# One PSUM bank for preparing and output work in attention, three for plain scores, output normalised on GpSimd

**Profiler page.** One profiled execution on the slowest core, in us unless ns is written; L12 is line 12 of the kernel. 1 busy time (PEld: TensorE's weight loads), 2 busy tenths in 40 slices (PEclk: granted clock), 3 DMA queues, 4 the chain that ended last, 5 costly groups with the idle time before them and its releaser, 6 DMA issues.

```text
span 1183.9 us, 28269 instructions
## 1 busy us (share of the span) xinstructions
PE 1091.3 (92%) x8392; PEld 608.8 (51%) x8392; DVE 999.5 (84%) x1931; ACT 874.6 (74%) x1629; POOL 585.3 (49%) x573
## 2 busy tenths in 40 slices
PE   4489999499999967999999999999999999999997
PEld 2267788378888843333444444444444444444332
DVE  6779976378888866899999999999999999999992
ACT  4355666377777741888888888888888888888886
POOL 0477777333333322274474474474474474474732
PEclk9589999799999985899999999999999999999999
DMA  7033453456666623232332332332332332332420
GB/s 236 32 116 130 163 183 110 133 161 185 183 178 184 186 69 71 47 73 64 83 74 60 84 72 58 85 72 58 85 71 58 85 70 59 86 67 63 106 49 26
DMA packets 111244, 117.67 MB, mean 99 GB/s; under 512 B 11600, under 2 KB 77520, under 8 KB 111184
## 3 DMA queue, kind: packets, MB, share of 16 engines
q1 hardware_dynamic: 102992, 100.14, 33.1%
q0 software_dynamic: 8192, 16.79, 4.7%
HBM read 47.68 MB, written 30.93 MB: 66 GB/s over the span
## 4 chain that ended last, share of the span: by engine, by line
PE 51%; DVE 4%; issue 3%; ACT 3%; POOL 2%; DMA 1%; POOLq 0%; SPq 0%; ACTq 0%; DVEq 0%
PE ps_out L517 20%; PE ps_t L504 20%; PE ps_s L495 4%; DVE maxima L687 3%; PE ps_t L468 1%; ACT probs L647 1%; PE ps_s L468 1%; PE ps_t L486 1%; PE ps_s L526 1%; PE ps_t L487 1%; PE ps_t L488 1%; ACT oT L628 1%; POOL routed L367 1%; DMA q_stack<-q_terms 0%; POOL xaT_lo L398 0%
## 5 line engine op out<-in xcount | busy, mean ns | idle before, releaser
L687 DVE TENSOR_REDUCE maxima<-ps_s 128x1 f32<-128x512 f32 x1024 | 632.9, 678 | 49.7 <-PE ps_s L495 43.9
L647 ACT ACTIVATE probs<-ps_t 128x512 f32<-128x512 f32 x1024 | 543.5, 598 | 62.3 <-PE ps_t L504 58.4
L517 PE MATMUL ps_out<-probs,v_one 128*18 128x256 f32 x4096 | 322.3, 387 | 10.9 <-ACT oT L628 6.6
L504 PE MATMUL ps_t<-q_stack,k_stack 32*128 32x512 f32 x1024 | 308.5, 498 | 0.9 <-ACT probs L647 0.9
L495 PE MATMUL ps_s<-k_stack,q_stack 32*128 32x512 f32 x1024 | 294.2, 504 | 6.9 <-DMA q_stack<-q_terms 5.6
L504 PEld LDWEIGHTS ps_t<-q_stack,k_stack 32*128 32x128 f32 x1024 | 132.5, 182 | 203.5 <-ACT probs L647 83.9
L1142 POOL DMA_INDIRECT slots_dram<-xn,slot_in x128 | 133.4, 1043 | 83.5 <-issue 41.2
L517 PEld LDWEIGHTS ps_out<-probs,v_one 128*18 128x18 f32 x4096 | 69.2, 96 | 138.7 <-ACT probs L647 84.2
L367 POOL DMA_INDIRECT routed<-routed_dram,slot_tile x128 | 122.1, 954 | 37.0 <-issue 35.3
L495 PEld LDWEIGHTS ps_s<-k_stack,q_stack 32*128 32x128 f32 x1024 | 128.8, 185 | 16.2 <-DVE maxima L687 8.0
L1480 POOL TENSOR_TENSOR t_w<-t_w_raw,t_w 128x768 fp32r<-128x768 f32 x39 | 72.2, 1853 | 128.0 <-ACT t_w L1576 128.0
(11 more groups left out here) (177 smaller groups left out, 1624.2 us busy)
## 6 DMA issues: line engine op xcount, KB each, us to landing
k_stack<-k_terms SPq DMA_DIRECT2D x64, 256.0 KB, 3.7
q_stack<-q_terms SPq DMA_DIRECT2D x64, 256.0 KB, 4.1
t_w_raw<-experts_dram SPq DMA_DIRECT2D x39, 384.0 KB, 3.3
t_xt<-slots_dram SPq DMA_DIRECT2D x39, 256.0 KB, 3.7
routed_dram<-t_y_out SPq DMA_DIRECT2D x39, 256.0 KB, 3.3
xn<-x_dram SPq DMA_DIRECT2D x16, 256.0 KB, 5.3
s_xt<-xnT SPq DMA_DIRECT2D x16, 256.0 KB
s_res<-x_dram SPq DMA_DIRECT2D x16, 256.0 KB
```

Source lines behind the costliest of these rows:

```text
L504: pe.matmul(ps_t[:, t_bank(b, off), :], k_stack[rows, g, m * P:(m + 1) * P], q_stack[rows, g, :], start=True, stop=True, tile_position=(j ...
L517: mm = pe.matmul(ps_out[j * ROWS:j * ROWS + 2 * PAIR_ROWS, cols], v_one[:, par, m, g * GROUP + j, c0:c0 + 2 * PAIR_ROWS], probs[:, m, j, c ...
L647: act.activation(probs[:, m, j, :], ps_t[:, t_bank(b, off), :], ACT.Exp).then_inc(t_freed, 1)
L687: dve.tensor_reduce(maxima[:, par, j * NB + n:j * NB + n + 1], ps_s[:, at, :], AX_X, ALU.max).then_inc(s_freed, 1)
```

**Starting point.**

- time, median of 3: 1188.74 us (1187.47 to 1188.92)
- the profiled execution, own time: 1185.78 us
- its span in the trace: 1183.9 us
- PE busy in the span: 1091.3 us (92%)
- DVE busy: 999.5 us (84%)
- ACT busy: 874.6 us (74%)
- POOL busy: 585.3 us (49%)

**Reference program.**

```python
xn = _layernorm(x)
# attention, H = 16, scale = 1/sqrt(8)
xa = xn * ln_g + ln_b
q, k, v = ((xa @ W + b).reshape(B, T, H, D // H) for W, b in ...)
w = softmax(einsum('bnhd,bmhd->bnmh', q, k) * scale, axis=2)
y = einsum('bnmh,bmhd->bnhd', w, v).reshape(B, T, D)
x = x + y + ffn(xn)
```

**Patch.** One PSUM bank moves from the plain scores (four banks to three) to a bank `ps_x` of its own, which the preparing and the turned output share. Their matmuls are cut into two or three pieces, one per step, put between a step's scores and its product with the values; `ASIDE` gives for each use its kind, group, first step and number of pieces. ScalarE now copies the turned output to SBUF (`o_raw`), which frees the bank; VectorE takes the reciprocals from that copy, and GpSimd makes the two products that VectorE made. Counts of semaphores are adjusted so that the rings stay in step.

```diff
-    SLOTS_S = 4
+    SLOTS_S = 3
...
+        o_raw = sb("o_raw", [P, T], F32)
...
+        ps_x = ctx.enter_context(nc.psum_tensor("ps_x", [P, T], F32))
...
-        EXTRA = {(0, 6): "vt", (1, 4): "xa", (2, 4): "q", (3, 0): "k", (3, 4): "v"}
+        ASIDE = (("out", 0, 4, 2), ("vt", 0, 7, 2), ("xa", 1, 3, 2), ("q", 2, 1, 3), ("out", 2, 5, 2),
+                 ("k", 3, 0, 3), ("v", 3, 4, 3))
...
+        def aside_piece(b, g, s):
+            for use in aside_uses(b):
+                kind, g0, s0, pieces = use
+                i = (g - g0) * STEPS + s - s0
+                if 0 <= i < pieces:
+                    return kind, i, pieces
+            return None, 0, 0
...
                     gather(b - 1)
+                    finish_output(b - 1, 2, 1 - par)
                     add_up(b - 1, 1 - par)
                 if prepares(b):
                     split_xa(b + 2)
                     split_q(b + 2, par)
+                finish_output(b, 0, par)
+                if prepares(b):
                     split_k(b + 2, par)
...
+            def finish_output(n, g, par):
+                pool.wait_ge(recip_ready, n * 2 + (g // 2 + 1))
...
+                o = o_raw[:, :].rearrange("p (n j r) -> p n j r", n=NB, r=ROWS)
+                for i in range(2):
...
+                    pool.tensor_tensor(dst, o[:, :, :, i * PAIR_ROWS:i * PAIR_ROWS + DH], rb,
+                                       ALU.mult).then_inc(attn_done, 1)
...
+            def prep_aside(kind, n, i, pieces):
+                if i == 0:
+                    wait_inputs(kind, n)
+                    x_free(x_use(kind, n))
+                mm = prepare(kind, n, ps_x[:, :], i, pieces)
+                if i == pieces - 1:
+                    mm.then_inc(x_filled, 1)
+
+            def turn_output(use, pairs, i, pieces):
+                if i == 0:
+                    pe.wait_ge(oT_ready, pairs)
+                    x_free(use)
+                for t in range(i * NB // pieces, (i + 1) * NB // pieces):
+                    mm = pe.transpose(ps_x[:, t * P:(t + 1) * P], oT[:, t * P:(t + 1) * P], ident[:, :])
+                if i == pieces - 1:
+                    mm.then_inc(x_filled, 1)
...
+                        kind, i, pieces = aside_piece(b, g, s)
+                        if kind == "out":
+                            turn_output(x_use("out", b, g), b * 2 + g // 2, i, pieces)
+                        elif kind:
+                            prep_aside(kind, b + (1 if kind == "vt" else 2), i, pieces)
                         m, h = divmod(s - PV_LAG, 2)
                         if m >= 0:
                             values(b, g, par, m, h)
...
-                        if s == 4 and g % 2 == 0 and not at_start(b, g):
-                            turn_output(*s_use(b, par, "out", g), b * 2 + g // 2)
-                        kind = extra_at(b, g, s)
-                        if kind:
-                            prep(kind, b + (1 if kind == "vt" else 2))
...
+            def take_output(use, pairs):
+                act.wait_ge(x_filled, use + 1)
...
+                act.activation(o_raw[:, :], ps_x[:, :], ACT.Copy).then_inc(x_freed, 1)
...
+                        kind, i, pieces = aside_piece(b, g, k // 2)
+                        if k % 2 and i == pieces - 1:
+                            if kind == "out":
+                                take_output(x_use("out", b, g), b * 2 + g // 2)
+                            elif kind == "vt":
+                                place_values(b + 1, 1 - par)
+                            elif kind:
+                                empty(kind, b + 2)
...
-            def finish_output(use, at, n, g, par):
...
+            def invert_sums(use, pairs):
+                dve.wait_ge(x_freed, use + 1)
...
+                o = o_raw[:, :].rearrange("p (n j r) -> p n j r", n=NB, r=ROWS)
                 dve.reciprocal(recip[:, :, :, :], o[:, :, :, DH:2 * PAIR_ROWS:PAIR_ROWS]).then_inc(recip_ready, 1)
...
-                    op = dve.tensor_tensor(dst, o[:, :, :, i * PAIR_ROWS:i * PAIR_ROWS + DH], rb, ALU.mult)
-                op.then_inc(s_freed, 1)
...
-                        if k == 9 and g == 2:
-                            finish_output(*s_use(b, par, "out", g), b, 0, par)
-                        if k == 9 and g == 0 and not at_start(b):
-                            finish_output(*s_use(b, par, "out", g), b - 1, 2, 1 - par)
+                        if k == UNITS - 1 and g % 2 == 0 and not at_start(b, g):
+                            invert_sums(x_use("out", b, g), b * 2 + g // 2)
```

More of the change, by code:

```diff
@@ L183, in attention_block @@
         t_freed = sem("t_freed")
+        x_filled = sem("x_filled")
+        x_freed = sem("x_freed")
         pv_done = sem("pv_done")
@@ L186, in attention_block @@
         recip_ready = sem("recip_ready")
+        attn_done = sem("attn_done")
         PARAM_DMAS = 2
@@ L190, in attention_block @@
         block = ctx.enter_context(nc.Block())
-        EXTRA = {(0, 6): "vt", (1, 4): "xa", (2, 4): "q", (3, 0): "k", (3, 4): "v"}
+        ASIDE = (("out", 0, 4, 2), ("vt", 0, 7, 2), ("xa", 1, 3, 2), ("q", 2, 1, 3), ("out", 2, 5, 2),
+                 ("k", 3, 0, 3), ("v", 3, 4, 3))
+        PER_X = len(ASIDE)
         LEAD_KINDS = ("xa", "q", "k", "v", "vt")
         LEAD_T = 2 * len(LEAD_KINDS) - 1
-        PER_T = GROUPS * UNITS + len(EXTRA)
+        PER_T = GROUPS * UNITS + 2
         LEAD_S = 2 * UNITS + 1
-        PER_S = GROUPS * (UNITS + 1) + 2
-        assert LEAD_T % BANKS == 0 and PER_T % BANKS == 0 and 2 * PER_S % SLOTS_S == 0
+        PER_S = GROUPS * (UNITS + 1) + 1
+        assert LEAD_T % BANKS == 0 and PER_T % BANKS == 0 and LEAD_S % SLOTS_S == 0 and PER_S % SLOTS_S == 0
         def fixed(v):
@@ L216, in ahead, with aside_uses, there @@
             return not fixed(b) or b * GROUPS + g + 2 < G_ALL
[L218 to L222, removed]
+        def aside_uses(b):
+            def there(kind, g):
+                return {"out": not at_start(b, g), "vt": has_next(b)}.get(kind, prepares(b))
+            return [use for use in ASIDE if there(use[0], use[1])]
+        def aside_piece(b, g, s):
[5 more added lines that the diff above has]
+            return None, 0, 0
@@ new lines, in x_base, with x_use @@
+        def x_base(b):
+            if fixed(b) and b == 0:
+                return 0
+            if fixed(b) and b == B - 1:
+                return (B - 2) * PER_X - 1 + len(aside_uses(B - 2))
+            return b * PER_X - 1
+        def x_use(kind, n, g=0):
+            if kind == "out":
+                if fixed(n) and n == B:
+                    return x_base(B - 1) + len(aside_uses(B - 1))
+                b = n
+            else:
+                b = n - 1 if kind == "vt" else n - 2
+            at, = [i for i, use in enumerate(aside_uses(b)) if use[0] == kind and (kind != "out" or use[1] == g)]
+            return x_base(b) + at
@@ new lines, in leads, with lead_unit, wait_turned, wait_emptied @@
+        def leads(kind, n):
+            return fixed(n) and n < 2 and (kind, n) != ("vt", 1)
+        def lead_unit(kind, n):
+            return n * len(LEAD_KINDS) + LEAD_KINDS.index(kind)
+        def wait_turned(eng, kind, n):
+            if leads(kind, n):
+                eng.wait_ge(t_filled, lead_unit(kind, n) + 1)
+            else:
+                eng.wait_ge(x_filled, x_use(kind, n) + 1)
+        def wait_emptied(eng, kind, n):
+            if leads(kind, n):
+                eng.wait_ge(t_freed, lead_unit(kind, n) + 1)
+            else:
+                eng.wait_ge(x_freed, x_use(kind, n) + 1)
@@ L224, in t_base, with t_counts @@
+        def t_counts(g, k):
+            return 2 if g % 2 and k == UNITS - 1 else 1
         def t_base(b):
-            if fixed(b) and b == B - 1:
-                return LEAD_T + (B - 2) * PER_T + GROUPS * UNITS + 1
             return b * PER_T + LEAD_T
[L229 to L243, removed]
+        def t_off(g, k):
+            return g * UNITS + k + g // 2
+        def t_bank(off):
+            return off % BANKS
@@ L245, in s_slots, with other_pair @@
+        def other_pair(k):
+            return (k + 2) % GROUP
         def s_slots(b):
@@ L252, in s_slots, with s_counts, s_use @@
                         uses.append(("max", g, 0))
-                    if k == 9 and g % 2 == 0 and not at_start(b, g):
-                        uses.append(("out", g, 0))
-            return uses
-        def s_use(b, par, kind, g, k=0):
+            return uses
+        def s_counts(g, k):
+            return 2 if g == GROUPS - 1 and k == UNITS - 1 else 1
+        def s_use(b, kind, g, k=0):
             off = s_slots(b).index((kind, g, k))
[L259 to L270, removed]
+            return b * PER_S + (LEAD_S + off), off % SLOTS_S
         def batches(eng, body):
@@ L309, in load_stacks, with load_shift @@
                                  terms[g * rows:(g + 1) * rows, par].bitcast(F32)).then_inc(stacks_loaded[g], 16)
```

(114 more changed lines are left out.)

54 lines of the change are left out of this document (22 added, 32 removed).

**Outcome.** The kernel now needs 5.5% more time.

The changed kernel took 1254.26 us (median of four, 1248.57 to 1255.99) where the kernel before took 1188.51 us: 1.0546 times as long, 95% interval 1.0520 to 1.0571. It is 66 us slower.

The account below looks back on a forecast made before the run. VectorE was taken to set the pace narrowly in steady attention. Removing 3.8 and adding 3.4 us per batch gave 6 us, less 1.5 for the tail: about 4 us faster, near 1184; predicted 1183 us, 8 in 10 between 1160 and 1203.

Parts of the forecast that it names:

- the strongest way to the other side: Plain steps: second scores matmul waits, 0.05 us more in 32 steps, 1.6 us per batch, near 1208 us; slower 0.36.
- what the change removes: Steady attention, VectorE: 2.8 us idle plus 1.0 us of products, up to 3.8 us per batch could go.
- The lost bank: Plain scores lose a reserve of one reduction, 0.628 us, so late steps reach VectorE more often; no separate price.
- Pieces: Cut preparing and turned output on TensorE: 17 pieces per batch at 0.15 us each, 2.5 us added per batch.
- ScalarE's two copies: ScalarE, two copies added to seven: 0.1 us lost at each of nine, 0.9 us per batch.
- Tail: Kernel's end: a copy and a longer chain through GpSimd add 1.5 us once.

**Why the prediction was wrong.**

I forecast 1183 us, a little faster, and 1160 to 1203 us; it took 1254.26 us, 66 us slower than before. I had named, as the strongest way to the other side, that three banks make a second scores matmul wait, and priced that at about 1208 us. The kind of wait was right, its place and its weight were not.

**The main cause is the fourth bank of the plain scores, and most of it is lost where an extra use shortens the ring, above all at the turned maxima.** With three banks instead of four for the plain scores and nothing else changed, the kernel took 1222.14 us against 1187.70 us: 34.4 of the 66 us. The banks are filled and freed in turn, as a ring. Once in every group of heads TensorE also turns the row maxima into a bank of the same ring. In a ring of three that leaves one bank for the next step's first scores, and the second scores wait until VectorE has reduced the scores just before the maxima; in the changed kernel's trace they start 0.56 us after the first (642.36 and 642.92 us), with the note that VectorE released them. TensorE issues in order, so the values and the next scores slip too and VectorE, which sets the pace, then runs dry (0.69 us, a piece of preparing among it). Letting each turned maxima take two uses in a ring of four, with nothing else changed, gave 1212.17 us: 24.4 us lost with all four banks there. Moving the turned maxima into another bank, with three banks kept, gave 1202.79 us. A batch has 68 uses, and to make them fit three banks the kernel also skips a place at each batch's end, which shortens the ring in the same way: with the turned maxima moved out only every second batch skipped one, and those batches were 0.6 us longer. Of the 15 us that three banks cost even without the maxima some 5 us are such skipped uses (an estimate from that 0.6 us); the rest was not followed further.

**The step that failed first: what the change removes.** I took 2.8 us per batch of VectorE's idle time as removable, because q, k and v are prepared in one go, and added the 1.0 us of its normalising products. The idle time grew to 5.6 us per batch, and it was the same 5.6 us with each use in one go as with the pieces. A bank of its own does not shorten the three matmuls that stand between two steps of scores: with each use in one go in the separate bank (and three banks for plain scores) the step that prepares v and the one behind it took 2.10 + 1.18 = 3.28 us, and 2.26 + 0.99 = 3.25 us in the kernel before. That points to TensorE's time and order, not to the bank, as what made VectorE wait there; no run gave the preparing its own bank and kept four for plain scores.

**The lost bank was in the sum only in words.** I wrote that the reserve of one reduction goes and gave it no price in the sum; it measured 2.0 us per batch (44.55 us before, 46.6 us with three banks alone). The rival in which I did price it spread 0.05 us over 32 plain steps, 1.6 us per batch. The size was near, partly by luck, for the place was another: the steps around the one extra use that the ring has in each group, where two steps took 0.4 to 0.6 us more in three of four groups.

**Pieces: they cost more than one go, and not less.** I put 2.5 us per batch on 17 pieces, against 2.8 us for the idle time behind uses in one go, so cutting them was to win 0.3 us. Doing each use in one go, with all else of the change kept, took 1237.51 us, 16.8 us less than in pieces, and 46.5 us per batch instead of 47.35: the pieces lose 0.85 us. A piece of one matmul holds the values back by 0.43 us (643.35 to 643.78 us), so three of them 1.29 us, where three in one go took 0.90 us in the kernel before:

```profile
779.40 0.51 PE L486 MATMUL ps_t<-xaT_hi,wp_hi 128*128 128x512 f32 x1
779.74 0.40 PE L487 MATMUL ps_t<-xaT_lo,wp_hi 128*128 128x512 f32 x1
779.98 0.39 PE L488 MATMUL ps_t<-xaT_hi,wp_lo 128*128 128x512 f32 x1
780.30 0.50 PE L504 MATMUL ps_t<-q_stack,k_stack 32*128 32x512 f32 x2
```

The Trainium skill, "TensorEngine Tiling (Array Packing)", section "Tiling Modes", says that changing the tiling mode drains TensorE; the trace agrees in that a matmul on all 128 rows, set between scores on 32 rows and values on 18 columns, costs more alone (0.43 us) than in a row of three (0.30 us each), but no run here takes the drain by itself.

**ScalarE's two copies: no net loss.** I charged lost reserve on ScalarE, 0.9 us per batch for nine of its operations, its two new copies among them. Taking out the copies and giving the products back to VectorE, with three banks and pieces kept, made a batch 0.95 us longer (48.3 us) and the kernel 1260.51 us. In that run the move of the products is worth about what I read from their 1.0 us per batch, net of the copies. The other seven operations were not taken by themselves.

**Tail: 1.5 us forecast, 5.7 us measured.** The last copy of `ps_out` starts 12.0 us before the end instead of 6.4 us. GpSimd by line over the end of the changed kernel (1236 to 1247 us; count | busy us, mean ns | idle before):

```profile
L409 POOL TENSOR_TENSOR routed<-routed,pick_tile 128x512 f32<-128x512 f32 x2 | 2.0, 1040 | 0.0
L417 POOL TENSOR_TENSOR total<-total,base 128x512 f32<-128x512 f32 x1 | 1.3, 1262 | 0.1
L415 POOL TENSOR_TENSOR total<-routed 128x512 f32<-128x512 f32 x1 | 1.3, 1261 | 0.2 <-POOL routed L409 0.2
L421 POOL TENSOR_TENSOR total<-total,attn 128x512 f32<-128x512 f32 x1 | 1.3, 1260 | 0.1
L434 POOL TENSOR_TENSOR attn<-o_raw,recip 128x128 f32<-128x128 f32 x2 | 0.8, 418 | 1.3 <-DVE recip L793 1.3
```

In the program the products (L434) stand before the adding up, so the weighting and the first two sums, 2.0 + 1.3 + 1.3 us, now wait for the last reciprocals; in the kernel before they were done by then and only the last sum of 1.3 us was left. Nor would moving the adding up alone win it back: the gather of the last batch stands behind the first half's products too and now ends at 1235.8 us, shortly before the last reciprocals. I had counted a longer chain and had not read GpSimd's order.

What is accounted for. In a steady batch, 44.55 us before and 47.35 us after: three banks alone make it 46.6 us, the rest of the change with each use in one go leaves it at 46.5 us, and the pieces add 0.85 us. That is all of the 2.8 us. Over the whole span 62.8 us are lost in the profiled execution: 5.0 us before the first copy of `ps_out` (4.25 us with three banks alone), 5.7 us in the tail, and 52.1 us between. Of these I estimate some 42 us for steady batches and 10 us for the stretches in which TensorE's clock fell (last section), from how much longer the times between copies are there than elsewhere; one gap of 2.33 us without a known reason is among the 10 us.

**What to carry to other kernels.**

Before taking a bank from a ring, count its uses in the tightest step and not in the plain one: a single extra use per group (here the turned maxima) decides how far the producer can run ahead, and an engine that issues in order passes its wait on to everything behind it. A place that is skipped to make the counts come out weighs like an extra use. Idle time of the engine that sets the pace is not removed by giving the work that caused it another buffer, if the producer's order and time stay the same. When work is moved to an engine, look at what it stands in front of in that engine's program, above all at the end of the kernel.

**What the runs showed of the hardware that was not expected.**

TensorE's granted clock fell in the middle of attention in the changed kernel, four times in the profiled execution; in the kernel before it is 1.00 from 490 us until TensorE is done. Three of the falls, by stretches (us; PE busy us and matmuls; granted clock, share of DMA, GB/s):

```profile
752.00:758.00 6.00, 6.00 (x59) 1.00 0.00 1
758.00:762.50 4.50, 4.33 (x37) 1.00 0.50 97
762.50:767.00 4.50, 4.50 (x37) 0.62 0.34 108
996.50:1001.00 4.50, 4.34 (x38) 1.00 0.44 89
1001.00:1008.00 7.00, 7.00 (x51) 0.55 0.33 93
1140.00:1145.30 5.30, 5.11 (x49) 1.00 0.30 46
1145.30:1148.00 2.70, 0.51 (x4) 1.00 0.74 207
1148.00:1153.00 5.00, 4.79 (x33) 0.54 0.21 58
```

A mean of 0.54 says that most of the stretch was spent at the lower of the two levels, 1.2 instead of 2.4 GHz. Ahead of the first fall stand two long steps, 1.88 us from 759.67 and 1.85 us from 761.55, in which TensorE waited for ScalarE and then for VectorE behind a turned maxima; some 0.3 us of the second are the fall itself, as the values at its end take 0.94 us instead of 0.63. Ahead of the last it did nothing for 2.33 us, in the middle of a step; TensorE's timeline there:

```profile
1145.26 0.50 PE L585 MATMUL ps_t<-q_stack,k_stack 32*128 32x512 f32 x2
1145.31 0.50 PE L576 MATMUL ps_s<-k_stack,q_stack 32*128 32x512 f32 x1
1148.13 0.56 PE L576 MATMUL ps_s<-k_stack,q_stack 32*128 32x512 f32 x1 [2.33 <-issue]
```

Nothing in the profile says what it waited for ("issue"). The run with each use in one go has such a gap too (2.40 us before 1135.43 us), and so has the one without ScalarE's copies (2.12 us before 1161.38 us). The Trainium skill, "TensorE: Matmul & The Clock Gate", section "Part 1: The HAM clock gate", describes a gate that halves the clock of a TensorE that has not been busy enough; the fall behind the gap of 2.33 us agrees with that, while ahead of the others no such gap stands (TensorE is shown busy for 4.33 of the 4.50 us to 762.50, and for 4.34 of the 4.50 us to 1001.00). Falls appear in the profiled executions of the changed kernel and of the two runs that keep its shared bank for preparing, and in none of the three that prepare in the ring of the turned scores, so the clock is a cost on top of the waits; in the changed kernel the batches that hold a fall took up to 50.8 us instead of 47.35. Why some long steps bring a fall and the same steps of most batches do not was not settled.
